# Opening of a gated attention and expert block: loads regrouped in two tiers, one set of products moved later

### What does this kernel compute?

```python
# x: 8 x 128 x 256 (1024 tokens), ctx: 8 x 128 x 64, all fp32
def xattn(q, latent_kv, Wq, Wkv_expand, Wout):       # 16 heads of 16
    qp = q @ Wq.T
    k, v = jnp.split(latent_kv @ Wkv_expand.T, 2, axis=-1)
    # split into heads: qh, kh, vh
    scores = einsum('bhqd,bhkd->bhqk', qh, kh) / sqrt(16)
    attn = softmax(where(causal, scores, lowest))
    return merge_heads(einsum('bhqk,bhkd->bhqd', attn, vh)) @ Wout.T

def ffn(x, Wr, Wg, Wu, Wd):                          # 8 experts, best 2 of each token
    # softmax of x @ Wr, top 2 with weights made to sum to 1
    # sum over the two experts: w_i * ((silu(x @ Wg[i]) * (x @ Wu[i])) @ Wd[i])
    ...

x = x + tanh(g_xattn) * xattn(layernorm(x), ctx, Wq, Wkv, Wout)
x = x + tanh(g_ffn) * ffn(layernorm(x), Wr, Wg, Wu, Wd)
```

### What was edited?

The transposed tokens come in three transfers (a quarter, a quarter, a half) in place of two halves. The key/value weights come in two transfers, key columns and value columns. In the first tier go the query weights, the context, the key columns, the first quarter of the transposed tokens, two blocks of token rows and the small constants. The value columns, the output weights and everything else are issued by SyncE after its wait. On TensorE the eight products `u` move from ahead of the keys to a place behind the first scores, the second half of the first queries and `values(0)`; three filler products stand ahead of the keys where one stood ahead of `u` and two behind it. On VectorE the second eviction of keys and the copy of `u` move behind the first `largest`; on ScalarE the eviction of `values(0)` moves behind the exponentials of group 0.

```diff
-        FILL_FIRST, FILL_WEIGHTS, FILL_KEYS, FILL_LAST, FILL_MOE = 6, 1, 2, 2, 10
+        FILL_FIRST, FILL_KEYS, FILL_LAST, FILL_MOE = 6, 3, 2, 10
...
-            def load_turned(half):
-                tok = bass.ts(half, HALF)
-                sp.dma_start(xTr[:, :, tok], xT_v[:, :, tok]).then_inc(in_xT[half], 16)
+            def load_turned(part):
+
+                tok = slice((0, QUARTER, HALF)[part], (QUARTER, HALF, NTOK)[part])
+                sp.dma_start(xTr[:, :, tok], xT_v[:, :, tok]).then_inc(in_xT[part], 16)
 
             sp.dma_start(wqr[:, 0, :], Wqr_v[:, 0, :]).then_inc(in_q, 16)
+            sp.dma_start(ctx, ctx2).then_inc(in_kv, 16)
             load_turned(0)
-            sp.dma_start(ctx, ctx2).then_inc(in_kv, 16)
             load_rows(0)
 
             sp.wait_ge(in_kv, 32)
             sp.wait_ge(in_xT[0], 16)
+            sp.dma_start(wkv[:, D:2 * D], Wkv2[:, D:2 * D]).then_inc(in_v, 16)
+            sp.dma_start(woN[:, :, :], Wo.rearrange("(c p) n -> p c n", p=P)).then_inc(in_oN, 16)
             sp.dma_start(cst[:, SMALL:], consts[:, SMALL:]).then_inc(in_ident, 16)
             load_turned(1)
+            load_turned(2)
             load_rows(1)
...
@@ scalar
             nc.scalar.dma_start(wqr[:, 1, :], Wqr_v[:, 1, :]).then_inc(in_q, 16)
-            nc.scalar.dma_start(wkv, Wkv2).then_inc(in_kv, 16)
-            nc.scalar.dma_start(woN[:, :, :], Wo.rearrange("(c p) n -> p c n", p=P)).then_inc(in_oN, 16)
+            nc.scalar.dma_start(wkv[:, 0:D], Wkv2[:, 0:D]).then_inc(in_kv, 16)
...
             first_queries(1)
-            values(0)
...
                     if n == 1:
+                        values(0)
                         values(1)
...
@@ vector
-
-            dve.wait_ge(u_done, 1)
-            nc.vector.tensor_copy(wo[:, :, D:R], ps[:, 6, 0:KC * E].rearrange("p (c e) -> p c e", e=E)).then_inc(u_set, 1)
             dve.wait_ge(in_small, 16)
             keys(0)
             statistics(0)
-            keys(1)
             dve.wait_ge(in_mask, 16)
...
             largest(0)
+            keys(1)
+
+            dve.wait_ge(u_done, 1)
+            nc.vector.tensor_copy(wo[:, :, D:R], ps[:, 6, 0:KC * E].rearrange("p (c e) -> p c e", e=E)).then_inc(u_set, 1)
...
@@ tensor
-            keep_busy(FILL_WEIGHTS)
-            pe.wait_ge(wqc_set, 1)
-            pe.wait_ge(in_oN, 16)
-            for c in range(KC):
-                for m in range(KC):
-                    mm = nc.tensor.matmul(ps[:, 6, E * c:E * c + E], woN[:, m, c * P:(c + 1) * P], wqc[:, m, D:R],
-                                          start=m == 0, stop=m == KC - 1)
-            mm.then_inc(u_done, 1)
             keep_busy(FILL_KEYS)
             pe.wait_ge(in_kv, 32)
             keys(0)
...
             first_queries(1)
+            pe.wait_ge(in_v, 16)
             values(0)
+            pe.wait_ge(in_oN, 16)
+            for c in range(KC):
+                for m in range(KC):
+                    mm = nc.tensor.matmul(ps[:, 6, E * c:E * c + E], woN[:, m, c * P:(c + 1) * P], wqc[:, m, D:R],
+                                          start=m == 0, stop=m == KC - 1)
+            mm.then_inc(u_done, 1)
...
                     values(1)
+                    pe.wait_ge(in_xT[1], 16)
                     more_queries(1)
...
-                    pe.wait_ge(in_xT[1], 16)
+                    pe.wait_ge(in_xT[2], 16)
```

More of the change, by code:

```diff
@@ L183, in build_gated_block @@
         in_x = [sem(f"in_x{i}") for i in range(len(PARTS))]
-        in_xT = [sem(f"in_xT{i}") for i in range(2)]
-        in_q, in_kv, in_small, in_mask, in_ident, in_rest, in_o, in_oN = (
-            sem("in_" + n) for n in ("q", "kv", "small", "mask", "ident", "rest", "o", "oN"))
+        in_xT = [sem(f"in_xT{i}") for i in range(3)]
+        in_q, in_kv, in_v, in_small, in_mask, in_ident, in_rest, in_o, in_oN = (
+            sem("in_" + n) for n in ("q", "kv", "v", "small", "mask", "ident", "rest", "o", "oN"))
         in_early = [sem(f"in_early{i}") for i in range(2)]
```

### What did one profiled run look like?

The page is one execution under the profiler, slowest core; times in us unless marked ns, Lnnn a source line. Parts: engine busy times, 40 slices in busy tenths (PEclk is TensorE's granted clock), DMA queues, the critical chain, the costliest instruction groups (busy, mean ns, idle before and its releaser), DMA issues.

```text
span 187.5 us, 3903 instructions
## 1 busy us (share of the span) xinstructions
PE 156.1 (83%) x1103; PEld 110.0 (59%) x1103; DVE 111.0 (59%) x477; ACT 96.2 (51%) x288; POOL 122.9 (66%) x154
## 2 busy tenths in 40 slices
PE   7299999999998989898791889999999999992000
PEld 7164577555555656565551448888888888881000
DVE  0107764978989889898968715445545445530291
ACT  2005475686687878786742315544554454551140
POOL 5004939799898988989703276677877868435071
PEclk9957999999999999999998589999999999999555
DMA  5789200082402350601000133223332333112792
GB/s 153 256 241 380 93 2 3 0 267 74 135 35 88 113 176 24 199 0 31 28 28 28 33 112 104 67 95 102 112 113 87 98 101 102 67 59 86 246 342 84
DMA packets 13348, 20.45 MB, mean 109 GB/s; under 512 B 1872, under 2 KB 8016, under 8 KB 13328
## 3 DMA queue, kind: packets, MB, share of 16 engines
q1 hardware_dynamic: 9120, 11.87, 19.6%
q0 software_dynamic: 2208, 6.03, 10.3%
q10 hardware_dynamic: 2000, 2.31, 3.5%
HBM read 15.09 MB, written 5.11 MB: 108 GB/s over the span
## 4 chain that ended last, share of the span: by engine, by line
PE 63%; DVE 18%; DMA 10%; issue 4%; POOL 1%; ACT 1%; ACTq 0%; SPq 0%; DVEq 0%
PE ps L1125 9%; PE ps L1126 8%; PE ps L1127 8%; PE ps L908 8%; DVE ps L649 5%; PE ps L882 5%; DMA first_weights<-Wo 4%; PE ps L1046 4%; PE ps L978 4%; DMA kb<-yout 3%; PE ps L1158 3%; PE ps L1136 3%; PE ps L991 2%; PE ps L877 2%; DVE negm L649 2%
## 5 line engine op out<-in xcount | busy, mean ns | idle before, releaser
L649 DVE CUSTOM_DVE_ANT_0 ps<-ps,cst,rstd_x 128x128 f32<-128x128 f32 x128 | 37.2, 353 | 5.1 <-PE ps L908 5.1
L509 ACT ACTIVATE prob<-ps,negm 128x128 f32<-128x128 f32 x128 | 37.1, 391 | 0.5 <-DVE negm L649 0.5
L431 POOL DMA_INDIRECT yout<-stage,idx x23 | 22.7, 986 | 13.3 <-ACT stage L575 8.2
L423 POOL DMA_INDIRECT qT<-xnd,idx x23 | 22.4, 974 | 9.2 <-issue 4.3
L378 POOL TENSOR_TENSOR W<-stage,W 128x512 fp32r<-128x512 f32 x18 | 22.8, 1269 | 1.4
L837 DVE TENSOR_TENSOR nrm<-ps,prob 128x256 f32<-128x256 f32 x23 | 9.8, 425 | 22.0 <-ACT prob L563 22.0
L908 PE MATMUL ps<-kb,qT 32*128 32x256 f32 x128 | 22.4, 426 | 0.4 <-ACT prob L509 0.3
L563 ACT ACTIVATE prob<-ps 128x256 f32<-128x256 f32 x23 | 8.8, 384 | 22.6 <-PE ps L1127 22.6
L1125 PE MATMUL ps<-W,xgT 128*128 x46 | 20.1, 437 | 0.0
L978 PE MATMUL ps<-cst,prob 128*128 128x128 f32 x124 | 19.5, 279 | 0.0
L375 POOL TENSOR_TENSOR W<-stage,one 128x512 fp32r<-128x512 f32 x18 | 18.7, 1039 | 0.0
(11 more groups left out here) (151 smaller groups left out, 328.4 us busy)
## 6 DMA issues: line engine op xcount, KB each, us to landing
stage<-Wgu SPq DMA_DIRECT2D x6, 512.0 KB, 4.0
stage<-Wd SPq DMA_DIRECT2D x6, 256.0 KB, 4.1
stage<-xT SPq DMA_DIRECT2D x2, 512.0 KB, 5.4
W<-Wgu SPq DMA_DIRECT2D x2, 512.0 KB, 6.4
xnd<-nrm SPq DMA_DIRECT2D x8, 128.0 KB, 2.2
kb<-yout SPq DMA_DIRECT2D x4, 256.0 KB, 4.8
kb<-yout ACTq DMA_DIRECT2D x4, 256.0 KB, 5.2
xs<-x SPq DMA_DIRECT2D x2, 256.0 KB, 6.2
```

The lines of the kernel that those rows point to most:

```text
L423: nc.gpsimd.indirect_dma_start(xg[:, t % SLOTS, :], None, xnd, bass.IndirectOffsetOnAxis(ap=idx[:, 0, t:t + 1], axis=0)).then_inc(xg_in[t ...
L431: nc.gpsimd.indirect_dma_start(yout, bass.IndirectOffsetOnAxis(ap=idx[:, 1, t:t + 1], axis=0), ys[:, t % SLOTS, :], None).then_inc(y_sent[ ...
L509: op = nc.scalar.activation(prob[:, n % 2, j * P:(j + 1) * P], ps[:, n % 4, j * P:(j + 1) * P], ACT.Exp, bias=negm[:, n % 4, j:j + 1], sca ...
L649: op = nc.vector.tensor_tensor_reduce(head, head, mask, rstd_x[:, b, :], LARGEST, ALU.add, ALU.min, negm[:, n % 4, j:j + 1])
```

### How fast was the old version?

| what | before |
|---|---|
| time, median of 3 runs | 188.7 us (186.45 to 189.32) |
| profiled execution, its time | 189.28 us |
| profiled execution, its span | 187.5 us |
| PE busy | 156.1 us (83%) |
| DVE busy | 111.0 us (59%) |
| ACT busy | 96.2 us (51%) |
| POOL busy | 122.9 us (66%) |

### Did it help?

New time over old: 0.9866, so faster.

| what | before | after |
|---|---|---|
| time, median of 20 runs each | 188.34 us (186.45 to 191.94) | 185.37 us (184.67 to 187.40) |
| ratio after to before, 95% interval | | 0.9866 (0.9839 to 0.9893) |
| profiled execution, its time and span | 189.28 and 187.5 us | 186.04 and 184.2 us |
| PE busy | 156.1 us (83%) | 156.0 us (85%) |
| DVE, ACT, POOL busy | 111.0, 96.2, 122.9 us | 111.4, 96.1, 122.8 us |

The kernel became faster by 1.3% (1.1 to 1.6), and the engines do the same work as before. The table counts all executions; the ratio leaves out those in a slower state of the chip, which is why it does not equal the quotient of the medians.

What follows compares the result with a forecast made beforehand. The opening was taken as bounded by transfers, then TensorE working in order. Keys 5 us sooner, less u's 1.29, net 3.7; plus 0.6 from the clock: 188.7 - 4.3 = 184.4 us, range 182.3 to 187.5.

Steps and rivals of the forecast that it cites:

- faster by over 2%: Whole kernel: the outcome held likeliest, chance 0.56, against 0.40 for within 2% and 0.04 for slower by over 2%.
- The output weights leave the wait ahead of the keys: Opening: the output weights, landing 9.25 us into the span, no longer delay the keys, which started at 11.73 us.
- The smaller first tier lets the keys start at 6.5 to 7 us: Opening transfers: first tier shrinks from about 1.87 to 1.23 MB, moved by about 6.2 us; keys start 5 us sooner.
- The idle stretch makes the clock fall, and a shorter one makes it fall for a shorter time; I count 0.6 us: TensorE's opening: idle shrinks from over 3 us to perhaps 1, so keys and queries spend less time at half clock; saves 0.6 us.
- u costs 1.29 us on the path again: TensorE's chain behind the first scores: u's products come back there, cutting the 5 us gain to net 3.7 us.
- The start of the attention carries through to the end: Attention: a tight VectorE and TensorE loop waiting for no transfer, so its earlier start lasts to the end, 4.3 us.
- The strongest way to end slower: After the first scores: thinner work keeps half clock until about 25 us, doubling 7 us of TensorE work; 191.7 us.

### Why the prediction held in direction and range, and where its sum was off

The main cause of the measured outcome (185.37 us after 188.34, ratio 0.9866) is the order of work (u, the output weights times the router's columns, behind the first scores, with the moves on VectorE and ScalarE that go with it), not the tiers, as the split and regrouped transfers are called here: TensorE no longer holds the keys behind the transfer of the output weights, and they start at 6.03 us in place of 11.73. With the new order and the old transfers the kernel took 185.18 us (ratio 0.9798, 0.9662 to 0.9935); with the new transfers and the old order it took 189.36 us (ratio 1.0075, 1.0032 to 1.0118). What kept the gain small is TensorE's clock: the stretch at half clock did not go away, it moved from the keys to the denser work of the first groups, and cost 3.3 us there in the profiled execution. That is near the long end: the mean granted clock of the whole span was 0.921 in this execution and 0.919 to 0.938 over all 20, so that others probably had a shorter stretch.

I forecast 184.4 us, a gain of 4.3; direction and range held, but the outcome that I held likeliest, faster by over 2%, did not come (it was 1.3%). The sum and what the two profiled executions show, from one chain to the other:

| step | forecast, us | measured, us |
|---|---|---|
| keys start sooner | -5 | -5.70 (11.73 to 6.03) |
| keys, first queries, second keys at full clock | in the next row | -2.44 (5.62 to 3.18) |
| clock, net of all | -0.6 | -2.44 + 3.26 = +0.8 |
| u back on the path behind the first scores | +1.29 | +0.99 |
| a wait on VectorE behind GpSimd | none | +0.50 |
| sum | -4.3 | -5.70 - 2.44 + 3.26 + 0.99 + 0.50 = -3.39; spans -3.3 |

That the sum missed by only 1 us is in part luck: of the two moves of the clock, -2.44 and +3.26 us, I had counted a small part of the first and none of the second, and they nearly cancel.

- *The output weights leave the wait ahead of the keys.* Right. No transfer stands on the chain any more up to the keys.
- *The smaller first tier lets the keys start at 6.5 to 7 us.* The time was about right (6.03), the reason only partly. With the new order on the old transfers the keys start at 7.16 us, as soon as the context has landed; 4.6 of the 5.7 us need no tier. With the tiers the keys wait for TensorE's own fillers and mean products, so that this start was 6.03, 6.76 and 7.07 us in three profiled executions with these transfers and this program ahead of the keys.
- *The idle stretch makes the clock fall, and a shorter one makes it fall for a shorter time; I count 0.6 us.* This is the step of the sum that failed: the clock's net was +0.8 us and not -0.6. Half of it is right: with the same gap filled by thrown-away products and nothing moved, the clock stayed at 1.00 over the keys and queries, and that kernel took 185.79 us (ratio 0.9886). But an idle stretch is not needed. After the change TensorE is busy for at least 0.93 us of each microsecond from 1 to 15 us, and the clock still went from 1.00 to 0.50 at about 15.2 us and stayed there to 22 us, as long as before (10.0 to 16.8). What TensorE did ahead of the fall was thin: products from 64 rows, u with 8 columns each, scores from strips of 32 rows. The four steps of the chain under it (values, queries, transposes, values) took 7.75 us in place of 4.49. Streaming 128 columns in each of u's four products (eight entries in the trace), of which 8 are used, kept the clock at 1.00 and brought the kernel to 182.91 us (ratio 0.9715, 0.9629 to 0.9800), 2.5 us under the changed kernel; the mean granted clock was 0.940 to 0.945 in all four executions. That thinness is what counts is not shown beyond that: with the gap filled the clock fell too, at 19.7 us, with u 10 us back, on the same sequence that the kernel before ran at full clock. What decides on a fall stays open.
- *u costs 1.29 us on the path again.* It cost 0.99; the 1.29 was read where the clock fell to half in the middle of it. Leaving u out altogether gained little (184.93 us): TensorE then stands still for 0.66 us in its place, until VectorE has evicted the second keys, and the clock fell at 16.7 us all the same.
- *The start of the attention carries through to the end.* Right: the lead was 3.39 us at 35 us and 3.3 us at the end. In all eight profiles what lies behind that point takes 148.9 to 149.5 us, so that the opening makes nearly all of the difference between them.
- *The strongest way to end slower: half clock to about 25 us on 7 us of work.* Half clock on this work was the right thing to name, though the clock did not stay down but fell anew at 15.2 us and was back at 22; its price was 3.3 us, not 7, so that the lead shrank but stayed.

The Trainium skill, page "TensorE: Matmul & The Clock Gate", Part 1, says that the clock gate follows how busy TensorE has been recently, and its section "Loop structure matters more than you think" puts the loss of the full clock down to long waits between products. The kernel before agrees (idle from 6.1 to 9.4 us, 0.50 from 10.0 us); the kernel after goes further, since its clock fell with no such wait, and widening u alone held it.

How much the tiers are worth with the clock held stays open: with u in 128 columns, the old transfers gave 184.46 us and the new ones 182.91, measured on two chips, but the profiles of the two show only 0.2 us between the starts of their keys.

### What carries over to other kernels?

When work is pulled ahead of a wait, ask not only what the wait cost but what the engine's clock does with the new sequence: look at the granted clock behind the change, and price a stretch at half clock by the same products at both levels. A busy TensorE was not enough here; where a few narrow products stand between wider ones, streaming more columns than are needed can be the cheaper form (here 0.1 us on the chain, and the kernel 2.5 us shorter). And before a transfer is split or moved, test the order alone: here it carried the gain, and the split alone made the kernel slower.

### What did the runs show of the hardware that was not expected?

- The granted clock fell to half with TensorE busy, as told above; in the opening of the executions profiled the stretch was 6.8 us long before and after the change, and 3.4 us with the new order on the old transfers, with u left out, and with the gap filled. With the new transfers and the old order there were both, one behind the other; with u in 128 columns there was none.
- The clock's row reads 1.00 from the start, but the first products do not run at it: the first six fillers took 2.93 us (0.49 each), and three fillers took 0.67 us (0.22 each) from 5.36 us in the changed kernel, but 1.21 us (0.40 each) from 5.86 us in the profile with u in 128 columns, although the program ahead of them is the same. The Trainium skill, page "TensorE: Matmul & The Clock Gate", Part 1, says that what is issued first runs at the lower clock; the durations agree, the row in the profile does not show it.
- A small VectorE operation can wait out the rest of a GpSimd instruction. The addition of eps to 128x4 numbers took 0.33 us before and 0.96 us after the change, and in both it ended within 0.04 us of the end of the GpSimd product that was running. So it did in all eight profiles, with 0.23 to 1.03 us; the same addition to 128x2 numbers, with no GpSimd instruction running, took 0.17. The timeline of before and, below, of after (start us, us, engine, line, operation):

```profile
32.50 1.04 POOL L375 TENSOR_TENSOR W<-W,one 128x512 fp32r<-128x512 f32 x1
...
33.24 0.33 DVE L607 TENSOR_SCALAR mv<-mv 128x4 f32<-128x4 f32 x1
```

```profile
29.02 1.26 POOL L382 TENSOR_TENSOR W<-W 128x512 fp32r<-128x512 f32 x1
29.36 0.96 DVE L610 TENSOR_SCALAR mv<-mv 128x4 f32<-128x4 f32 x1
```

In this profile that wait is the 0.50 us of the table: from the third pair of scores to the scores at 35 us (26.76 to 38.56 us before, 22.87 to 35.17 after) the chain took 11.80 or 11.81 us in the six profiles with 0.23 to 0.47 us for the addition, 12.30 with 0.96, and 12.37 with 1.03 (u left out). The Trainium skill, page "GPSIMD Engine Reference", section 8 "Key points", says that GpSimd shares its SBUF interfaces with VectorE, with contention for VectorE instructions in a 2-port perf mode or with two SBUF inputs. These rows fit shared interfaces, with the rest of the GpSimd instruction as the price; whether this addition runs in such a mode no row shows.
